# Non-local block and graph attention: a second graph row bank in PSUM, operand copies on ScalarE, a spread scale chain, and weighing one step late

## The edit

Layer 1 gets two row banks (1 and 2) wherever it runs; layer 0 keeps bank 0 beside it and banks 0 and 1 when alone. The third bank is won by dropping `proj_ps`: projections and layer 0's values go into `turn_ps`, so several waits name a later release. The first four row tiles of layer 1 move from `graph_fill` into the end of `graph_last`, and the other 28 are placed anew. The 16 operand copies of an image go from DVE (from `k1a`, 16 bits) to ACT (from `x1`, with the scale). The chain of small scale operations is cut into five parts, placed behind different steps. In the solo slots of layer 0, PE weighs chunk t-1 at step t.

```diff
+    ROW1_AT = {}
+    for row in range(PER, 32):
+        ROW1_AT.setdefault(13 * (row - PER) // 14, []).append(row)
+    TILE1 = [13 * (PER * tile - PER) // 14 for tile in range(8)]
+    X1_HI_AT = {max(TILE1[tile] - 6, 0): tile for tile in range(2, 8)}
+    X1_LO_AT = {TILE1[tile] - 3: tile for tile in range(2, 8)}
+    VALUES1_AT = {TILE1[tile] + 2 if tile else 0: tile for tile in range(8)}
...
-        row_ps = psum("row_ps", [P, 2, GROUP], F32)
+        row_ps = psum("row_ps", [P, 3, GROUP], F32)
...
-        proj_ps = psum("proj_ps", [P, GROUP], F32)
-
-        theta_ps, phi_ps, v0_ps = col_ps[:, 0, :], acc_ps[0], proj_ps
+
+        theta_ps, phi_ps, v0_ps = col_ps[:, 0, :], acc_ps[0], turn_ps
...
-            return row_ps[:, (layer + i) % 2 if two else layer, :]
+            if layer == 1:
+                return row_ps[:, 1 + i % 2, :]
+            return row_ps[:, i % 2 if two else 0, :]
...
-                pe.wait_ge(row_free[layer], tile0(b, layer, g) + kt * PER + i + (1 if two else 2))
+                pe.wait_ge(row_free[layer], tile0(b, layer, g) + kt * PER + i + (1 if two or layer == 1 else 2))
...
-            def step(layer, b, g, kt, c, two_rows):
+            def step(layer, b, g, kt, c, two_rows, late=0):
...
-                weigh(b, layer, g, kt, c, False)
+                if t >= late:
+                    weigh_tile(b, layer, g, t - late)
...
+                weigh_tile(b, layer, g, s - late)
+                if late and s == T[layer] - 1:
+                    weigh_tile(b, layer, g, s)
...
-                pe.matmul(proj_ps[:, :], w_out[:, :], y_t[:, :], start=True, stop=True)\
+                pe.matmul(turn_ps[:, :], w_out[:, :], y_t[:, :], start=True, stop=True)\
...
-                        step(0, b, g, kt, c, True)
+                        step(0, b, g, kt, c, True, 1)
...
-                    if u == 7 and b is not None:
-                        turn_rows(1, b, g - 1, yt_free[0], group_no(e, g) + 2)
+                    if u == 6 and b is not None:
+                        turn_rows(1, b, g - 1, x1_ready, group_no(e, g) + 2)
+                    if u == 9 and b is not None:
+                        pe.wait_ge(yt_free[1], group_no(b, g) + 1)
...
+                        if k >= BC:
+                            rows1(e, k - BC, False)
...
+                act.activation(q1a[0:C, cols], x1[0:C, cols], ACT.Copy, scale=by[0:C])
+                act.activation(q1b[0:C, cols], x1[0:C, cols], ACT.Copy, scale=by[0:C])\
+                    .then_inc(x1_copies_ready, 1)
...
-            def x1_copies(b, j):
-
-                cols = bass.ds(j * GROUP, GROUP)
-                v.wait_ge(x1_hi_ready, group_no(b, j) + 1)
-                v.tensor_copy(q1a[0:C, cols], k1a[0:C, cols])
-                v.tensor_copy(q1b[0:C, cols], k1a[0:C, cols]).then_inc(x1_copies_ready, 1)
...
-                    if k == 3 and g == NG - 1:
-                        image_scales(b + 1)
+                    if k < 5 and g == NG - 1:
+                        image_scales(b + 1, k)
+                    if k == 5 and g == NG - 1:
                         scale_bias(b + 1)
```

More of the change, by code:

```diff
@@ L441, in turn_maxima_1, with weigh_tile @@
                 mm.then_inc(max_psum_ready[1], 1)
-            def step(layer, b, g, kt, c, two_rows):
+            def weigh_tile(b, layer, g, t):
+                if t < NC:
+                    weigh(b, layer, g, t // PER, t % PER, t == NC - 1)
+                else:
+                    weigh_bank(b, g, t - NC)
+            def step(layer, b, g, kt, c, two_rows, late=0):
                 t = kt * PER + c
@@ L449, in step, with end_step @@
                 col_tile(b, layer, g, t + 2)
-                weigh(b, layer, g, kt, c, False)
-            def end_step(layer, b, g, k, two_rows, turn):
+                if t >= late:
+                    weigh_tile(b, layer, g, t - late)
+            def end_step(layer, b, g, k, two_rows, turn, late=0):
                 s = NC - PER + k
@@ L611, in fill_alone @@
                 for k in range(PER + BC):
-                    first_end(0, e, k, True, lambda: turn_maxima_0(e, 0, peak_all_ready, e + 1))
+                    first_end(0, e, k, True, lambda: turn_maxima_0(e, 0, v32_ready[0], group_no(e + 1, 0)))
             def fill0(e, u):
@@ L635, in solo_slot_0 @@
                         if (kt, c) == (6, 0) and g == NG - 1:
-                            turn_peak(b + 1, yt_free[0], before + 1)
+                            turn_peak(b + 1, x1_ready, before + 1)
                 for _, k in SOLO_END[0]:
                     if g > 0:
-                        end_step(0, b, g, k, True, lambda: turn_maxima_0(b, g + 1, yt_free[0], before + 1))
+                        end_step(0, b, g, k, True, lambda: turn_maxima_0(b, g + 1, x1_ready, before + 1), 1)
                     else:
-                        end_step(0, b, g, k, True, lambda: turn_maxima_0(b, g + 1, bank_max_ready, before + 1))
+                        end_step(0, b, g, k, True, lambda: turn_maxima_0(b, g + 1, bank_max_ready, before + 1), 1)
             def solo_slot_1(b, g):
@@ L675, in pair_slot @@
                         if (kt, c) == (5, 3) and last:
-                            turn_peak(e + 1, yt_free[0], n0 + 2)
+                            turn_peak(e + 1, x1_ready, n0 + 2)
                 for layer, k in PAIR_END:
@@ L682, in pair_slot @@
                     else:
-                        end_step(1, b, s, k, False, lambda: turn_maxima_1(b, s + 1, yt_free[0], n0 + 2))
+                        end_step(1, b, s, k, False, lambda: turn_maxima_1(b, s + 1, x1_ready, n0 + 2))
             def graph_last(b, e, f):
@@ L708, in graph_last @@
                             pe.wait_ge(exp_ready[1], tile0(e, 1, 0))
[L709 to L714, removed]
+                        first_end(0, f, k, k < BC,
+                                  lambda: turn_maxima_0(f, 0, v32_ready[0], group_no(f + 1, 0)))
+                        if k >= BC:
+                            rows1(e, k - BC, False)
             def graph_fill(b, e, f):
@@ L720, in beside @@
                 def beside(u):
-                    for row in ROW_AT.get(u - 2, ()):
+                    if u == 0 and f is None:
+                        for row in range(PER):
+                            rows1(e, row, True)
+                    for row in ROW1_AT.get(u, ()):
                         rows1(e, row, two_rows)
-                    if u - 4 in TILE_AT:
-                        project_values(1, e, TILE_AT[u - 4])
+                    if u in VALUES1_AT:
+                        project_values(1, e, VALUES1_AT[u])
                     if u == 7 and b is not None:
@@ L954, in graph_fill @@
                             end_step(0, f, 0, u - NC + PER)
[L955 to L958, removed]
+                    if u in X1_HI_AT:
+                        x1_hi(e, X1_HI_AT[u])
+                    if u - 2 in VALUES1_AT:
+                        values32(e, VALUES1_AT[u - 2])
                     if u in GRAPH_FIRST:
@@ L1073, in graph_fill @@
                         split(f, 0, 0, kt, c)
-                    if u + 3 in TILE_AT and TILE_AT[u + 3] > 1:
+                    if u in X1_LO_AT:
                         if f is not None:
                             after_split(0, f, 0, u + 1)
-                        x1_lo(e, TILE_AT[u + 3])
-                        pool.wait_ge(x1_lo_ready, group_no(e, TILE_AT[u + 3]) + 2)
+                        x1_lo(e, X1_LO_AT[u])
+                        pool.wait_ge(x1_lo_ready, group_no(e, X1_LO_AT[u]) + 2)
                 if f is not None:
@@ L1131, in peak_of_image, with image_bounds @@
                 v.tensor_reduce(peak_all[:, :], turn_ps[:, 0:P], AX_X, ALU.max).then_inc(peak_all_ready, 1)
-            def image_scales(b):
+            def image_bounds(b):
                 n = b * 11
@@ L1145, in image_scales, with image_powers @@
                 v.tensor_tensor(bound[:, 4:5], bound[:, 4:5], peak_all[:, :], ALU.add).then_inc(scale_step, 1)
+            def image_powers(b):
+                n = b * 11
                 v.wait_ge(scale_step, n + 4)
@@ L1151, in image_scales, with image_units @@
                 powers(bound[:, :], 6).then_inc(scale_step, 1)
+            def image_units(b):
+                n = b * 11
                 v.wait_ge(scale_step, n + 7)
@@ L1159, in image_scales, with image_factors @@
                 v.tensor_scalar(inv1, pow_dn[:, 4:6], 0.125, None, ALU.mult).then_inc(scale_step, 1)
+            def image_factors(b):
+                n = b * 11
+                scale0, inv0, factor, b_scaled, logit, lift = scales0(b)
+                scales1_next = scales1(b)
+                sc1, inv1 = scales1_next[:, SC1], scales1_next[:, INV1]
                 v.wait_ge(scale_step, n + 8)
@@ L1175, in image_scales, with image_lifts @@
                                        ALU.mult, ALU.mult).then_inc(scale_step, 1)
+            def image_lifts(b):
+                n = b * 11
```

(31 more changed lines are left out.)

## What the kernel has to compute

```python
theta, phi, g = conv1x1(x, ...)                     # 32 channels each
f  = einsum('bcn,bcm->bnm', theta, phi)             # 4096 x 4096 per image
y  = einsum('bnm,bcm->bcn', softmax(f), g)
f1 = einsum('bcn,ck->bnk', phi, mb) * 32 ** -0.5    # 4096 x 256
y1 = einsum('bnk,ck->bcn', softmax(f1), mb)
x1 = conv1x1(y, W) + x + conv1x1(y1, Wz1)           # end of layer 0

f   = einsum('bic,bcj->bij', x1^T, x1)              # layer 1, 4096 x 4096
out = einsum('bij,bjc->bic', softmax(f), x1^T @ weight)^T + x1
```

## Where the time went without the edit

| what | before |
|---|---|
| median of 3 runs | 5641.13 us (5631.88 to 5641.24) |
| profiled execution: its time, its span | 5646.7 us, 5644.9 us |
| mean granted TensorE clock | 0.938 |
| busy: PE, DVE, ACT, POOL | 5045.6, 4612.8, 3421.9, 3438.3 us |
| chain that ended last | PE 64%, DVE 29%, issue 2%, ACT 2%, POOL 2% |
| PE idle for `row_ps` on a DVE row maximum, layer 0 and layer 1 (L347, L350) | 113.4 us and 82.8 us |
| PE idle for a rest by DVE and by POOL (L401) | 118.7 us and 43.5 us |
| one ACT copy of 128x512 with scale into `k1a` (L864) | 0.71 us |

### Profiler output for the unedited kernel

The page is one execution under the profiler, slowest core; times in us unless marked ns, Lnnn a source line. Parts: engine busy times, 40 slices in busy tenths (PEclk is TensorE's granted clock), DMA queues, the critical chain, the costliest instruction groups (busy, mean ns, idle before and its releaser), DMA issues.

```text
span 5644.9 us, 131416 instructions
## 1 busy us (share of the span) xinstructions
PE 5045.6 (89%) x54408; PEld 3008.3 (53%) x54408; DVE 4612.8 (82%) x7816; ACT 3421.9 (61%) x5185; POOL 3438.3 (61%) x3054
## 2 busy tenths in 40 slices
PE   5877999879998799978999789997899979999899
PEld 2333656536655466644556446564566635566466
DVE  7877999679986799868988689886899868987676
ACT  4565666646666566665666556665566655666455
POOL 4665666656666566666666566665666665666434
PEclk8987999989999899998999899997999989999899
DMA  0000000000000000000000000000000000000000
GB/s 20 11 7 1 8 7 7 5 2 8 7 7 5 4 6 7 7 5 4 9 7 5 5 4 9 7 7 3 3 9 7 7 3 2 3 4 3 3 5 5
DMA packets 17187, 34.25 MB, mean 6 GB/s; under 512 B 3600, under 2 KB 4304, under 8 KB 16592
## 3 DMA queue, kind: packets, MB, share of 16 engines
q1 hardware_dynamic: 16592, 25.85, 1.6%
HBM read 17.45 MB, written 8.39 MB: 5 GB/s over the span
## 4 chain that ended last, share of the span: by engine, by line
PE 64%; DVE 29%; issue 2%; ACT 2%; POOL 2%; SPq 0%; DMA 0%; DVEq 0%; POOLq 0%; ACTq 0%
PE acc_ps L401 16%; DVE max_part L1212 12%; PE row_ps L350 7%; PE row_ps L347 7%; PE row_ps L351 7%; PE col_ps L374 6%; PE col_ps L375 6%; DVE w_rest L1244 6%; PE col_ps L371 5%; PE acc_ps L406 2%; PE acc_ps L405 2%; POOL w_rest L983 2%; DVE max_cols L1234 2%; DVE v L1207 1%; DVE neg_max L1217 1%
## 5 line engine op out<-in xcount | busy, mean ns | idle before, releaser
L983 POOL TENSOR_TENSOR w_rest<-w_exp 128x512 f16<-128x512 f32 x2672 | 3033.3, 1148 | 1995.3 <-ACT w_exp L775 1969.3
L775 ACT ACTIVATE w_exp<-col_ps,scales 128x512 f32<-128x512 f32 x4096 | 2813.6, 687 | 1939.2 <-PE col_ps L375 1201.9
L1212 DVE TENSOR_REDUCE max_part<-row_ps 128x1 f32<-128x512 f32 x4096 | 2743.8, 684 | 818.7 <-PE row_ps L351 454.5
L401 PE MATMUL acc_ps<-v,w_exp 128*128 128x65 f16 (+1 forms) x14336 | 1741.3, 209 | 172.5 <-DVE w_rest L1244 118.7
L401 PE MATMUL acc_ps<-v,w_rest 128*128 128x65 f16 (+1 forms) x14336 | 1727.1, 208 | 0.0
L401 PEld LDWEIGHTS acc_ps<-v,w_exp 128*128 128x128 bf16 x14336 | 1256.6, 100 | 821.6 <-DVE w_rest L1244 241.6
L401 PEld LDWEIGHTS acc_ps<-v,w_rest 128*128 128x128 f16 x14336 | 1212.3, 100 | 446.5 <-issue 43.4
L1244 DVE TENSOR_TENSOR w_rest<-w_exp 128x512 f16<-128x512 f32 x1424 | 1170.1, 825 | 87.7 <-ACT w_exp L775 87.2
L347 PE MATMUL row_ps<-k,q 96*128 96x512 f16 x2048 | 834.8, 411 | 131.4 <-DVE max_part L1212 113.4
L350 PE MATMUL row_ps<-k1a,q1a 128*128 128x512 f16 x2048 | 810.6, 396 | 90.9 <-DVE max_part L1212 82.8
L371 PE MATMUL col_ps<-q,k 98*128 98x512 f16 x2048 | 819.8, 400 | 2.5 <-ACT w_exp L775 2.5
(11 more groups left out here) (157 smaller groups left out, 4714.4 us busy)
## 6 DMA issues: line engine op xcount, KB each, us to landing
x_sb<-x_dram SPq DMA_DIRECT2D x128, 128.0 KB, 2.8
out_dram<-out_sb SPq DMA_DIRECT2D x64, 128.0 KB, 2.4
w_stat<-wstat_dram SPq DMA_DIRECT2D x1, 192.0 KB, 2.5
w_proj<-weights_dram SPq DMA_DIRECT2D x1, 144.0 KB, 2.8
bank<-bank_dram SPq DMA_DIRECT2D x1, 128.0 KB, 2.2
g_bias<-g_bias_dram SPq DMA_DIRECT2D x1, 64.0 KB, 2.0
ident<-ident_dram SPq DMA_DIRECT2D x1, 64.0 KB, 2.1
w_out<-out_w_dram SPq DMA_DIRECT2D x1, 32.0 KB, 2.2
```

The costliest lines, as they stand in the source:

```text
L401: mm = pe.matmul(at, part, values, start=opens, stop=last, skip_group_check=True)
L775: act.activation(w_exp[layer][:, t % PER, :], col_bank_of(layer, t, two_cols(b, layer, g)), ACT.Exp, scale=by).then_inc(exp_ready[layer], 1)
L983: pool.tensor_tensor(w_rest[layer][:, c, :], w_exp[layer][:, c, :], upper(exp_upper[layer], c, 0, GROUP), ALU.subtract)\
L1212: v.tensor_reduce(max_part[layer][:, i, kt:kt + 1], row_bank_of(layer, i, two), AX_X, ALU.max)\
```

## On the chip

Run time went down by 2.9%.

| kernel | median, us | ratio to before, 95% interval |
|---|---|---|
| before | 5639.22 (5631.88 to 5641.24) | |
| after | 5480.59 (5463.19 to 5482.67) | 0.9714 (0.9692 to 0.9736) |

What follows compares the result with a forecast made beforehand. PE, busy 460.08 of 475 us, was taken to bound the pair slots. Solo slots 27, seven boundaries 56, the last 1 and the scale chain 3 sum to 87 us off, giving 5554 us, range 5490 to 5612 us.

Steps and rivals of the forecast that it cites:

- The pair slots: Layer 1 beside layer 0: PE is the bound, so the second row bank gives at most 0.5 us a slot, left out.
- The boundaries: Between runs of pair slots: copies off DVE and two banks win 8 us each, 56 us over seven, last one 1 us.
- The sum by waits: At a boundary: 5 of 8.1 us of copies, 4 of 16.1 us of DVE waits, less 1 for the shared bank: 8 us.
- The last fill: Last boundary, without layer 0 beside it: claimed to win 1 us.
- The solo slots: Layer 0 alone: weighing one step later removes nearly all PE waits for the rest of a chunk, 27 us; DVE limits next.
- The scale chain: Chain of small scale operations, spread out: worth about 3 us over all.
- The way to the other side: Boundaries: ACT copies delay exponentials, `turn_ps` makes PE wait for DVE; 24 us lost over seven, 5665 us; chance of slower 0.06.

## Review

### Why the prediction was wrong

It forecast 5554 us, 87 us off, and the kernel took 5480.59 us, 158.6 us off and below the range's 5490. The main cause of the outcome is the second row bank for layer 1: alone on the kernel before, with the shared bank for projections that it needs, it took off 80.5 us, half of the whole (the copies on ACT alone took off 31.9 us), and about half of that came from the pair slots, for which the prediction had put nothing into its sum. Out of the changed kernel the bank was worth less: taking it out cost 45.8 us, putting the copies back on DVE 53.4 us.

In the stages below, a solo slot is a group of layer 0 of image 0 alone, a pair slot a group of layer 1 beside one of layer 0 of the next image, and a fill the second part of a boundary between two runs of pair slots, in which layer 1 of an image starts. The stage times are those of the profiled executions, which lie 164.0 us apart.

- **The pair slots: the step that failed.** The prediction read PE's 460.08 us busy of 475 us, at a clock of 0.99, as PE being the bound, allowed at most 0.5 us a slot and left it out. A steady slot fell from 74.96 to 74.00 us, all of it in PE's busy time; with the second bank taken out of the changed kernel it took 74.94 us again, and with the bank alone on the kernel before 74.01 us. The busy time held waits: a matmul of 65 columns is recorded as 0.19 us but the next can start 0.03 us later, so a wait of up to 0.16 us for a row bank leaves no idle time. Six pair slots at a clock of 1.00 took 447.5 us with the bank out and 442.3 us with it, which makes 37 us over the seven images; the traces show 32 us (taken out) and 42 us (alone), as some slots ran at a lower clock. Pair slots 1 to 6 won 52.9 us in all, so some 16 us of that go with the clock of single slots. The Trainium skill, "Perfetto Trace Analysis", section "Identifying the Most-Contended Engine", says that the busy share of matmuls is no good measure of how near PE is to its limit, since they are pipelined. This trace agrees: 97% busy, and 1.3% of the slot was still to be had.
- **The boundaries: waits fell, and the clock was left out.** Forecast were 57 us; first boundary, finishing and fill parts won 78.9 us (8.8 - 3.7 + 73.8). The finishing parts gave nothing and the first six fills 10.1 to 12.0 us each, against 8 forecast for a boundary. Of the fills' 73.8 us only 27.5 us were idle time of PE; the other 46.3 us were PE's busy time on the same matmuls. That time holds hidden waits as above, and it goes with the granted clock, which lay at 0.73 to 0.76 in the first six fills before and at 0.80 to 0.86 after, between PE's levels of 1.2 and 2.4 GHz. The sum by waits had no term for it. What raised the clock is not shown, and less idle time alone is not it: with the copies back on DVE fills with 24.3 us of idle time ran at 0.81, where fills of before with as much ran at 0.73. The last fill, without layer 0 beside it, was forecast at 1 us and won 7.2; there the copies on ACT alone gave 5.6 us, with the clock up from 0.83 to 0.90, and the bank alone 0.5 us, as layer 1 had two banks there before.
- **Which part did it in the fill** can't be split by simple sums. Putting copies back on DVE in the changed kernel cost the fills 37.2 us, taking the bank out 17.5 us and using the old places 23.9 us; alone on the kernel before, the bank gave 39.8 us and the copies 25.4 us. Much of that is clock: at 0.80 to 0.81 one fill of the changed kernel lost 4.9 us by the copies and about 1 us each by the bank and by the old places, and at 0.76 one fill of the kernel before won 2.8 us by the copies (94.03 to 91.24 us). The parts relieve the same ring of PE and DVE; that the new places, with a denser run of maxima, need DVE free of copies is likely but not shown. Copies put back also stood at new steps, so their 37.2 us are theirs only beside the new places.
- **The solo slots: the wait went, another took its place.** Forecast were 27 us, from PE's waits for the rest of a chunk; measured were 16.9. These waits did fall, from 25.0 to 8.3 us in six slots, but PE then stood 18.4 us for row banks (8.2 before) and longer for maxima. That DVE is the next limit was said; that it would take more than a third of the gain was not. With late weighing and the spread chain undone, the eighth slot ended 9.5 us later, at a higher clock (0.91 against 0.89). Beside the kernel with the bank alone, whose solo slots weigh in their own step at the same 0.89, six slots win 8.3 us and the whole stage 15.3 us.
- **The scale chain: too small.** Forecast were 3 us in all; at one clock it is 1.0 us in each of six last pair slots. These slots won 15.2 us together, and the rest of that is not split between bank and clock.
- **The way to the other side did not come true.** It had the copies on ACT stand in front of exponentials and PE wait for DVE at the shared `turn_ps`, for 5665 us. ACT did pay 11.4 us a fill for the copies, but was busy for only 54.12 of 84.35 us, and the fill got shorter. The shared `turn_ps` showed as waits for `y_t` of 4.9 us in six solo slots.

What stays open is how much of each stage is clock, and what sets it: the parts that were undone one by one cost 45.8, 53.4, 38.9 and 37.3 us, 175 us together against 158.6, and the clocks of last slots and fills differ from kernel to kernel. Each kernel's stages were read from one execution.

### What to carry to other kernels

A PE that is busy for 97% of a stretch may still be waiting: look at how far apart its matmuls start, and where a start comes late ask which single buffer it waited for. A second bank for the buffer that a slower engine empties can pay even if the waits shown are small: here they came to 0.6 us in a slot, and the bank won 0.96 us. Judge a part by taking it out and by putting it in alone: in a ring of engines the two differ (17.5 us and 39.8 us for the bank in the fills, clocks included), and compare only stretches at the same granted clock.

### What was not expected of the hardware

- The same code in the six solo slots took 251.99 us (granted clock 0.89) before and 246.39 us (0.92) in the kernel that differs only in its copies, which run later. The last fill, the same code with and without the second bank taken out, took 83.67 us at 0.90 and 87.34 us at 0.82. What sets the clock there was not found.
- Two windows of after, the sixth pair slot of image 0 and of image 1, same program:

```profile
892.28:965.85 73.57, 70.68 (x840) 44.63 (x836) 65.52 (x110) 48.26 (x72) 48.63 (x43) 1.00 0.03 7
1559.43:1635.47 76.04, 73.20 (x830) 45.76 (x827) 65.50 (x110) 48.26 (x72) 48.63 (x43) 0.95 0.02 7
```

A clock of 0.95 instead of 1.00 costs 2.5 us here, more than the bank wins in a slot. Five of the seven sixth slots of before took 77.0 us or more, and two of the seven of after 76 us, so part of the 52.9 us that these slots won is this.
- ACT's copies of 64 partitions took 0.71 us each, as did those of 128 partitions by the same 512 columns.
